# GpSimd's set-up behind the token gather: two disjoint zero memsets in place of one, and waits on own semaphores in place of three drains

## The chip, the cores and the metric

The kernel runs as one program on all 8 cores of one Trainium2 chip. A run's time is the device time in microseconds of the slowest core. The time before the change is the median of three runs, 179.89 us (179.22 to 182.76). One more execution was recorded by the hardware profiler on every core; its own time is 180.38 us, and the longest of its eight spans, that of core 6, is 178.6 us. In it the spans of the eight cores lie between 175.4 and 178.6 us. The cores exchange nothing during the run.

## The reference

The network is an early fusion of an image stream and a text stream, followed by two blocks over the joined sequence:

- image (`tok`): four samples of 512 tokens with 64 channels in two signals; attention within a signal and between the signals. With the gains `alpha` and `gamma` of zero only the cross part counts, but the gains are inputs and are applied.
- text (`txt`): 77 tokens per sample. `x = item_emb[item_seq] + pos_emb`, a gather of rows of a table of 100,001 rows by the token numbers, and then four transformer layers (layer norm, 8-head causal attention with a padding mask, a feed-forward block of 512 with bias `b1`), and a last layer norm.
- the two are joined to 589 rows of 128; then a block of linear causal attention, and a block of softmax attention followed by 8 gated experts.

What matters here is how the text stream begins:

```
x = item_emb[item_seq] + pos_emb[None, :s, :]
mask = causal | (attention_mask == 0)
for l in range(L):
    h = layer_norm(x, ln1_g[l], ln1_b[l])
    ... scores = where(mask, -inf, scores) ...
    x = x + gelu(h2 @ W1[l] + b1[l]) @ W2[l] + b2[l]
```

## The kernel before, in words

Two cores share one sample; both compute its attention keys and values, and each its own half of the later rows. Each of the five engines has a hand-written program: a list of steps in a fixed order, with the text steps woven into the image steps by a table (`TEXT_AFTER`). No scheduler moves anything at run time: an engine executes its list from front to back and stands still wherever a semaphore that a step waits for has not come. TensorE's list also holds `KEEP_WARM` matmuls on a zero tile between the steps.

SyncE issues the loads in a fixed order (`load`, L421). The first ten come at once: image weights and inputs, constants, position rows, the first text weights, row parameters, the mask row `pad` (spread to 77 partitions), the bias `txt_b1`, and `mix`. Then SyncE waits for `embedded`, the semaphore of the token gather, and issues the rest (text weights from `txt_w` L421 on, linear block, experts). ScalarE's queue loads the token numbers.

GpSimd (the code calls it `pool`) begins with memsets. At L467 it waits for the token numbers and starts the gather of 77 rows as an indirect DMA, which lands in `tx`. Behind it come memsets: `tv`, then all of `tones` to zero (L472), then a drain (L473), then the two parts of `tones` that must be one (L474, L475), and seven further memsets up to `ones_col` (L482). `tones` holds, for the two heads of a group, columns of ones in one block and zeros in the other. After this the step list begins:

- `text_mask` (L538): waits for the loads of `pad` and of the constants, copies the identity to bf16 (`identb`, L541), turns the mask row into 0 or -1e30 (L542), drains (L543), adds the causal mask (L544, `tmaskb`).
- `text_bias` (L546): waits for the load of `txt_b1`, rounds it to a high half (L548, named b_high in the trace), spreads columns of the identity (`picked`, L549), drains (L550), and subtracts to get the low half (L551, b_low in the trace).
- `t_turn1` of layer 0 (L566): waits for the sum of embedding and position rows, adds a bias row (L569, `tx_res`), waits for the variance `tx_ve`, and raises it to the power -1/2 (L486, `tx_rs`).

VectorE's step `embed` (L1383) waits for the gather, adds the position rows (L1387), and forms mean and variance (`moments`, to `tx_ve` at L1377). When GpSimd has written `tx_rs`, VectorE normalises the rows to `tx_n` (L1445), and TensorE turns them (L609). That is where text layer 0 starts on TensorE; the matmuls of the image scores and of the other text steps have line L612.

The drains at L473, L543 and L550 stand between an instruction and one that reads or overwrites what it wrote, on the same engine. Further drains stand in later steps of GpSimd (`prepare`, `lin_project`, `split`, `y`).

Of the kernel before, what the change touches and what calls it, by code (L numbers as in the profile page):

```python
# [18 lines left out]
ALU = mybir.AluOpType  # L19
# [9 lines left out]
NEG = -1.0e30  # L29
# [9 lines left out]
LAYERS, HEADS, HD, FF = 4, 8, 16, 512  # L39
# [145 lines left out]
def fusion_kernel(nc, A, out_img, out_txt):  # L185
    ctx = ExitStack()
    with ctx:
        def sb(name, shape, dt=F32):
            return ctx.enter_context(nc.sbuf_tensor(name, shape, dt))
# [11 lines left out]
        pad = sb("pad", [TXT, TXT])  # L201
        txt_w = sb("txt_w", [P, LAYERS, NTW])
        txt_b1 = sb("txt_b1", [P, P])
        b1_high = sb("b1_high", [P, P], F32R)
# [12 lines left out]
        def const(name, width, rows_=P):  # L217
            return cst[0:rows_, CONST[name]:CONST[name] + width]
# [81 lines left out]
        tones = sb("tones", [TXT, 2, 2 * HD])  # L300
# [82 lines left out]
        S = {}  # L383
        for n in ("""in_tok in_tokv in_const in_masks in_idx in_pos in_pad in_mix in_b1 in_cols in_rows0 in_rows in_txth0 in_txtw0 in_txtw1 in_txtw2 in_txtw3 in_lin in_ffn in_w1 in_w2 warm_ready embedded
                  zeroed prepared b1_split
                  projected qk_high k_spread v_copied qk_ready score max_done row_full row_done st_full exp_done pv_full tok_out
                  tok_stat lin_rate lin_norm lt_full lt_done kq_full lin_exp lk_done lq_done v_full v_done kt_full kt_done qbd a_full masked o_full on_done
                  state_full sbd ot_full ot_done y_lin resid f_rate f_norm
                  ft_full ft_done kv_full kv_done q_full q_bd q_sq ssq_full rq_done k_sq k_rate k_norm fkt_full fkt_done
                  fs_full f_max f_exp f_prob fpt_full fpt_done fo_full fo_done y_full y_done w1_split y_split wo_done gate_w_full gate_w_done   # L390
                  g_full g_shift g_exp g_ready gt_full gt_done gs_full gs_done up_full gelu down_full res_full res_done hid_gated gs_used acc_done fin_full fin_done fin_copied stored
                  t_sum t_stat t_rate t_norm t_res t_n1 t_h1 t_kv t_q t_qs t_ks t_vs t_s t_sh t_e t_pt t_pTa t_pTb t_pv t_ctx  t_o t_n2 t_h2 t_f1 t_g t_f2
                         x_pe x_act x_dve x_pool""").split():
            S[n] = ctx.enter_context(nc.semaphore(n))
# [6 lines left out]
            pool="rates head_queries f_rates key_rates query_rates".split())  # L401
# [54 lines left out]
        def _(pool):  # L456
# [12 lines left out]
                in_offset=bass.IndirectOffsetOnAxis(ap=tok_idx[:, 0:1].bitcast(U32), axis=0),  # L469
            ).then_inc(S["embedded"], 16)  # L470
            pool.memset(tv[:, :, :], 0.0)
            pool.memset(tones[:, :, :], 0.0)  # L472
            pool.drain()  # L473
            pool.memset(tones[:, 0, 0:HD], 1.0)  # L474
            pool.memset(tones[:, 1, HD:2 * HD], 1.0)  # L475
            pool.memset(xv[:, :, LV:LVA], 1.0)
# [61 lines left out]
            def text_mask(_):  # L538
                pool.wait_ge(S["in_pad"], 16)
                pool.wait_ge(S["in_const"], 16)  # L540
                pool.tensor_copy(identb[:, :], ident)  # L541
                pool.tensor_scalar(pad[:, :], pad[:, :], 0.0, NEG, ALU.is_equal, ALU.mult)  # L542
                pool.drain()  # L543
                pool.tensor_tensor(tmaskb[:, :], pad[:, :], const("tmask", TXT, TXT), ALU.add).then_inc(S["prepared"], 1)  # L544

            def text_bias(_):  # L546
                pool.wait_ge(S["in_b1"], 16)
                pool.tensor_copy(b1_high[:, :], txt_b1[:, :])  # L548
                pool.tensor_copy(picked[:, :, :], ident[:, 0:KT * LAYERS].unsqueeze(2).broadcast_to([P, KT * LAYERS, TXT]))  # L549
                pool.drain()  # L550
                pool.tensor_tensor(b1_low[:, :], txt_b1[:, :], b1_high[:, :].bitcast(F32), ALU.subtract).then_inc(S["b1_split"], 1)  # L551

            def prepare(_):
# [44 lines left out]
            def x_f_rates(_):  # L598
                pool.wait_ge(*x_at("dve", "query_lengths"))
                power(xrq[0:FH * OWNT, :], xrq[0:FH * OWNT, :], 1, FH * OWNT).then_inc(S["x_pool"], 1)  # L600

            run("pool", dict(prepare=prepare, split=split, y=y, text_mask=text_mask, text_bias=text_bias, values=values, lin_scores=lin_scores, lin_project=lin_project, f_squares=f_squares, f_query_rates=f_query_rates, t_turn1=t_turn1, t_turn2=t_turn2,
                     x_norm=x_norm, x_scores=x_scores, x_f_norm=x_f_norm, x_f_lengths=x_f_lengths, x_f_rates=x_f_rates))


        @block.tensor
        def _(pe):
# [22 lines left out]
            def project(_):  # L630
                pe.wait_ge(S["warm_ready"], 1)
                set_spare(5, UNITS_A * (CH + 1), 512 - UNITS_A * (CH + 1))
                keep_warm(18, start=True)
                pe.wait_ge(S["in_tok"], 32)
                for k in range(2):
                    product(ps[:, (0, 4)[k], :], tok_w[:, k * P:(k + 1) * P], xT[:, :]).then_inc(S["projected"], 1)
                pe.wait_ge(S["in_tokv"], 16)
                for half in range(2):
                    for t in range(2):
                        j = 2 * half + t  # L640
                        mm = product(ps[:, 2 + half, t * 256:(t + 1) * 256], xT[:, j * P:(j + 1) * P], tok_w[:, 2 * P:4 * P])
                    mm.then_inc(S["projected"], 1)
# [79 lines left out]
            def lin_turn_keys(_):  # L722
                pe.wait_ge(S["lk_done"], 2)
                pe.wait_ge(S["v_done"], 2)
                pe.wait_ge(S["lq_done"], 2)
                set_spare(1, 0, 512)
                for i in range(TT):
                    mm = transpose(ps[:, 0, i * P:(i + 1) * P], lk[:, i * P:(i + 1) * P])
                mm.then_inc(S["kt_full"], 1)
# [76 lines left out]
            def f_query(_):  # L806

                transpose(ps[:, 3, NOWN:NOWN + P], ffn_w[:, FW["o"]:FW["o"] + D])
                product(ps[:, 3, 0:NOWN], ffn_w[:, FW["q"]:FW["q"] + D],
                        fT[:, :].rearrange("p (t c) -> p t c", t=TT)[:, :, 0:OWN]).then_inc(S["q_full"], 1)  # L810
# [1031 lines left out]
```

## Time and profile before

| | before |
|---|---|
| median of 3 runs | 179.89 us (179.22 to 182.76) |
| the profiled execution, its own time | 180.38 us |
| its longest span (core 6) | 178.6 us |
| TensorE busy on core 6 | 162.7 us (91%) |
| VectorE | 100.0 us (56%) |
| ScalarE | 74.1 us (41%) |
| GpSimd | 50.1 us (28%) |
| chain that ended last | PE 64%, VectorE 13%, issue 8%, ScalarE 6%, GpSimd 5% |

A span runs from a core's first to its last instruction; the run's time also holds what lies around it, 180.38 - 178.6 = 1.78 us here. Busy time is that of an engine's own instructions; waiting, drains and the issue of DMAs are not in it. "Issue" in the chain of waits is time in which an engine stood still without a releaser that the profile knows. The granted clock is given as a share of TensorE's full 2.4 GHz, 0.50 being 1.2 GHz.

### The profile page before, as it was taken

What the parts mean: (1) busy time and instruction counts of PE and PEld (TensorE: products, weight loads), DVE (VectorE), ACT (ScalarE), POOL (GpSimd) and SP (SyncE); (2) the same over time, 40 slices, a digit from 0 to 9 for tenths busy, and PEclk for the clock granted to TensorE, in tenths of its full rate; (3) what the DMA queues carried; (4) which work ended last, traced back from release to release, by engine and by line L of the source; (5) the groups of instructions that cost most, each with busy time, mean ns of one, the idle gap of its engine ahead of it and who ended that gap; (6) DMA issues with size and microseconds to landing.
All of it is one profiled execution on the core that took longest, in us unless ns stands there. A gap on an engine that the chain in (4) does not pass through costs nothing.

```text
span 178.6 us, 3187 instructions; the slowest of 8 cores (175.4 to 178.6 us)
## 1 busy us (share of the span) xinstructions
PE 162.7 (91%) x1168; PEld 124.7 (70%) x1174; DVE 100.0 (56%) x272; ACT 74.1 (41%) x162; POOL 50.1 (28%) x91
## 2 busy tenths in 40 slices
PE   7984999999999979799999996999889998999993
PEld 5652778987899645677677875656765587888881
DVE  3294767287642882634868455636565234866442
ACT  2250135845267545062321156541444295333430
POOL 7056002110073142201050524360120488451000
PEclk9999699999999999957999999999999999999999
DMA  5659998980000000000000000000000000000001
GB/s 129 123 154 260 331 305 199 358 299 29 0 6 2 0 0 0 4 0 0 2 4 0 4 0 0 0 0 4 0 2 4 0 0 0 0 4 0 2 0 34
DMA packets 5435, 10.06 MB, mean 56 GB/s; under 512 B 1171, under 2 KB 2260, under 8 KB 5420
## 3 DMA queue, kind: packets, MB, share of 16 engines
q1 hardware_dynamic: 5156, 9.78, 18.5%
q8 instruction: 9, 0.15, 0.4%
q10 hardware_dynamic: 232, 0.04, 0.3%
q0 software_dynamic: 32, 0.04, 0.1%
q14 instruction: 6, 0.05, 0.1%
HBM read 9.71 MB, written 0.15 MB: 55 GB/s over the span
## 4 chain that ended last, share of the span: by engine, by line
PE 64%; DVE 13%; issue 8%; ACT 6%; POOL 5%; DVEq 2%; POOLq 1%
PE ps L612 57%; PE ps L609 6%; ACT L1148 1%; DVE la L1464 1%; POOL tx_rs L486 1%; POOLq L473 1%; DVE nmax L1413 1%; DVE ts L1625 1%; DVE tok_o L1431 1%; POOL picked L549 1%; DVEq L1624 1%; DVE tx_n L1445 1%; DVE xl L1445 1%; DVE tnm L1623 1%; ACT fqbd L1211 1%
## 5 line engine op out<-in xcount | busy, mean ns | idle before, releaser
L612 PE MATMUL ps<-warm 128*128 128x252 bf16 (+2 forms) x114 | 22.3, 322 | 1.7 <-POOL warm L457 1.3
L1259 ACT ACTIVATE hid<-ps,cols 128x296 f32<-128x296 f32 x32 | 13.8, 506 | 11.0 <-PE ps L612 10.9
L612 PE MATMUL ps<-hid,w 128*128 128x296 f32 x64 | 17.2, 414 | 0.5 <-DVE hid L1571 0.5
L612 PEld LDWEIGHTS ps<-warm 128*128 128x128 bf16 x120 | 12.4, 110 | 7.3 <-issue 2.7
L612 PEld LDWEIGHTS ps<-v_tok,probT 128*128 128x128 f32 x128 | 15.9, 192 | 1.1 <-ACT probT L1171 0.8
L612 PE MATMUL ps<-v_tok,probT 128*128 128x65 f32 x128 | 16.3, 271 | 0.2 <-DVE tok_o L1431 0.2
L1571 DVE TENSOR_TENSOR hid<-ps,hid 128x296 f32<-128x296 f32 x28 | 11.1, 458 | 7.7 <-PE ps L612 7.4
L612 PEld LDWEIGHTS ps<-hid,w 128*128 128x128 f32 x64 | 11.7, 190 | 3.7 <-DVE hid L1571 0.7
L1171 ACT ACTIVATE probT<-ps 128x512 f32<-128x512 f32 x16 | 9.2, 590 | 10.7 <-PE ps L612 10.7
L1148 ACT ACT_TABLE_LOAD x9 | 11.5, 1283 | 0.2
L1413 DVE TENSOR_REDUCE nmax<-ps 128x1 f32<-128x512 f32 x16 | 10.7, 684 | 0.4 <-PE ps L612 0.3
L612 PE MATMUL ps<-y_high,w_high 128*128 128x296 f32 x28 | 9.7, 345 | 0.0
L575 POOL TENSOR_TENSOR tx_res<-tx,rows 77x128 f32<-77x128 f32 x4 | 1.8, 453 | 27.9 <-DVE tx L1647 27.9
L530 POOL TENSOR_TENSOR w_low<-w,w_high 128x512 fp32r<-128x512 f32 x7 | 8.9, 1277 | 1.0
L612 PEld LDWEIGHTS ps<-lv,la 128*128 128x128 f32 x64 | 8.2, 192 | 0.3
L612 PEld LDWEIGHTS ps<-thT,txt_w 128*128 128x128 f32 x48 | 7.5, 226 | 1.3 <-issue 0.8
L612 PE MATMUL ps<-y_high,w_low 128*128 128x296 f32 x28 | 8.4, 299 | 0.0
L612 PE MATMUL ps<-y_low,w_high 128*128 128x296 f32 x28 | 8.3, 298 | 0.0
L612 PE MATMUL ps<-kbd,qT 128*128 128x512 f32 x16 | 7.4, 482 | 0.7 <-DVE nmax L1413 0.7
L612 PE MATMUL ps<-thT,txt_w 128*128 128x77 f32 x48 | 7.8, 307 | 0.2 <-ACT thT L1301 0.2
L612 PE MATMUL ps<-lv,la 128*128 128x65 f32 x64 | 7.9, 269 | 0.0
L612 PE MATMUL ps<-q2T,kbd 128*128 128x256 f32 x32 | 7.7, 321 | 0.0
(312 smaller groups left out, 351.8 us busy)
## 6 DMA issues: line engine op xcount, KB each, us to landing
w<-in_w SPq DMA_DIRECT2D x16, 256.0 KB, 12.7
txt_w<-in_txt_w SPq DMA_DIRECT2D x3, 768.0 KB, 11.6
lin_w<-in_lin_w SPq DMA_DIRECT2D x1, 640.0 KB, 9.3
txt_w<-in_txt_w SPq DMA_DIRECT2D x1, 512.0 KB, 3.3
rows<-in_rows SPq DMA_DIRECT2D x1, 308.0 KB
ffn_w<-in_ffn_w SPq DMA_DIRECT2D x1, 260.0 KB, 10.9
tok_w<-in_tok_w SPq DMA_DIRECT2D x2, 128.0 KB, 3.5
xT<-in_xT SPq DMA_DIRECT2D x1, 256.0 KB, 2.9
```

Of the source, the lines that this page charges most:

```text
L473: pool.drain()
L486: return pool.tensor_tensor(dst, src, neghalf[0:rows_, 0:n], ALU.pow)
L530: pool.tensor_tensor(w1_low[:, e, :], w1[:, e, :], w1_high[:, e % 3, :].bitcast(F32), ALU.subtract).then_inc(S["w1_split"], 1)
L575: pool.tensor_tensor(tx_res[:, :], tx[:, :], row("b2", l), ALU.add).then_inc(S["t_res"], 1)
L609: return pe.transpose(dst, src, cst[0:rows_in, CONST["ident"]:CONST["ident"] + rows_in])
L612: return pe.matmul(dst, lhsT, rhs, start=start, stop=stop, skip_group_check=True)
L1148: act.activation(unused[:, k:k + 1], nothing[:, :], function)
L1171: act.activation(probT[:, u % 3, :, :, :], ps[:, 2 + u % 2, :].rearrange("p (k t l) -> p k t l", k=2, t=2), ACT.Exp, scale=DQ ** -0.5).the ...
L1259: act.activation(hid[:, e % 2, f, :], ps[:, (0, 1, TA, TB)[f], 0:NALL], ACT.Gelu_apprx_tanh, bias=col("eb", e * EK + f)).then_inc(S["gelu" ...
L1413: dve.tensor_reduce(nmax[:, i, c:c + 1], ps[:, u % 2, :], AX.X, ALU.max, negate=True).then_inc(S["max_done"], 1)
L1445: return dve.scalar_tensor_tensor(dst, x, mean, rate.broadcast_to([n, D]), ALU.subtract, ALU.mult)
L1571: dve.tensor_tensor(hid[:, e % 2, f, :], ps[:, 4 + e % 2, 0:NALL], hid[:, e % 2, f, :], ALU.mult).then_inc(S["hid_gated"], 1)
```

## The change

Three places of GpSimd's program are written anew; no other engine's program is touched.

1. The zero memset over all of `tones` becomes two memsets over the two blocks that stay zero, and the drain behind it is gone: the four memsets of `tones` no longer overlap.
2. In `text_mask` the scaling of `pad` increments a semaphore of its own, `pad_scaled`, and GpSimd waits for that in place of the drain.
3. In `text_bias` the rounding to the high half increments `b1_rounded`, and GpSimd waits for that ahead of the subtraction in place of the drain behind `picked`.

```diff
-                  fs_full f_max f_exp f_prob fpt_full fpt_done fo_full fo_done y_full y_done w1_split y_split wo_done gate_w_full gate_w_done 
+                  pad_scaled b1_rounded fs_full f_max f_exp f_prob fpt_full fpt_done fo_full fo_done y_full y_done w1_split y_split wo_done gate_w_full gate_w_done 
...
             pool.memset(tv[:, :, :], 0.0)
-            pool.memset(tones[:, :, :], 0.0)
-            pool.drain()
+            pool.memset(tones[:, 0, HD:2 * HD], 0.0)
+            pool.memset(tones[:, 1, 0:HD], 0.0)
             pool.memset(tones[:, 0, 0:HD], 1.0)
             pool.memset(tones[:, 1, HD:2 * HD], 1.0)
...
                 pool.tensor_copy(identb[:, :], ident)
-                pool.tensor_scalar(pad[:, :], pad[:, :], 0.0, NEG, ALU.is_equal, ALU.mult)
-                pool.drain()
+                pool.tensor_scalar(pad[:, :], pad[:, :], 0.0, NEG, ALU.is_equal, ALU.mult).then_inc(S["pad_scaled"], 1)
+                pool.wait_ge(S["pad_scaled"], 1)
                 pool.tensor_tensor(tmaskb[:, :], pad[:, :], const("tmask", TXT, TXT), ALU.add).then_inc(S["prepared"], 1)
...
-                pool.tensor_copy(b1_high[:, :], txt_b1[:, :])
+                pool.tensor_copy(b1_high[:, :], txt_b1[:, :]).then_inc(S["b1_rounded"], 1)
                 pool.tensor_copy(picked[:, :, :], ident[:, 0:KT * LAYERS].unsqueeze(2).broadcast_to([P, KT * LAYERS, TXT]))
-                pool.drain()
+                pool.wait_ge(S["b1_rounded"], 1)
                 pool.tensor_tensor(b1_low[:, :], txt_b1[:, :], b1_high[:, :].bitcast(F32), ALU.subtract).then_inc(S["b1_split"], 1)
```

The order of instructions on the engines shows the same. On GpSimd, from the gather on, with the semaphores waited for in brackets:

```order
 L467 DMA tx<-in_item_emb,tok_idx 77x128 [waits in_idx]
 L471 MEMSET tv 77x256
-L472 MEMSET tones 77x64
+L472 MEMSET tones 77x16
+L473 MEMSET tones 77x16
 L474 MEMSET tones 77x16
 L475 MEMSET tones 77x16
```

One memset more stands there, and drains, which are not listed, fall away. Further on in the same list, in the steps `text_mask`, `text_bias` and `t_turn1` (b_high and b_low are the halves of the bias):

```order
 L542 TENSOR_SCALAR pad<-pad 77x77
-L544 TENSOR_TENSOR tmaskb<-pad,cst 77x77
+L544 TENSOR_TENSOR tmaskb<-pad,cst 77x77 [waits pad_scaled]
 L548 CAST b_high<-txt_b 128x128 [waits in_b1]
 L549 CAST picked<-cst 128x1232
-L551 TENSOR_TENSOR b_low<-txt_b,b_high 128x128
+L551 TENSOR_TENSOR b_low<-txt_b,b_high 128x128 [waits b1_rounded]
 L569 TENSOR_TENSOR tx_res<-tx,rows 77x128 [waits in_rows0,t_sum]
 L486 TENSOR_TENSOR tx_rs<-tx_ve,neghalf 77x1 [waits t_stat]
```

Nothing changes its place; two instructions gain a wait on GpSimd's own semaphores.

## Rows read from the trace of the kernel before

**Rows 1.** Chain of waits, core 6, 4 to 17 us: start us, us, what

```profile
4.65 5.88 issue
15.91 0.56 POOL tx_rs L486
```

**Rows 2.** Timeline of GpSimd, core 6: start us, us, engine line op out<-in [idle before]

```profile
10.53 0.11 POOL L474 MEMSET tones<- 77x16 f32 x1 [5.88 <-issue]
11.98 0.28 POOL L541 CAST identb<-cst 128x128 bf16<-128x128 f32 x1
13.17 0.34 POOL L544 TENSOR_TENSOR tmaskb<-pad,cst 77x77 bf16<-77x77 f32 x1 [0.15 <-issue]
13.70 1.21 POOL L549 CAST picked<-cst 128x1232 fp32r<-128x1232 f32 x1
15.05 0.45 POOL L551 TENSOR_TENSOR b_low<-txt_b,b_high 128x128 fp32r<-128x128 f32 x1
15.88 0.58 POOL L486 TENSOR_TENSOR tx_rs<-tx_ve,neghalf 77x1 f32<-77x1 f32 x1
```

**Rows 3.** Timeline of SyncE's DMA issues, core 6, same columns

```profile
3.86 0.35 SPq L421 DMA_DIRECT2D pad<-in_pad  x1
4.26 0.35 SPq L421 DMA_DIRECT2D txt_b<-in_txt_b  x1
10.40 0.33 SPq L421 DMA_DIRECT2D txt_w<-in_txt_w  x1
```

**Rows 4.** DMA issues, core 6: out<-in, engine, op, count, KB, us from issue to landing

```profile
txt_b<-in_txt_b SPq DMA_DIRECT2D x1, 64.0 KB, 6.4
tx<-in_item_emb,tok_idx POOLq DMA_INDIRECT x1, 7.4
```

**Rows 5.** Timeline of VectorE, core 6

```profile
12.34 0.29 DVE L1387 TENSOR_TENSOR tx<-tx,pos 77x128 f32<-77x128 f32 x1
13.34 0.15 DVE L1377 TENSOR_SCALAR tx_ve<-tx_mv 77x1 f32<-77x1 f32 x1
16.49 0.35 DVE L1445 SCALAR_TENSOR_TENSOR tx_n<-tx,tx_mv,tx_rs 77x128 f32<-77x128 f32 x1 [2.40 <-POOL tx_rs L486]
```

**Rows 6.** Timeline of TensorE, first text transpose on cores 0, 1, 4, 5, 6, in that order

```profile
17.81 0.29 PE L609 MATMUL ps<-cst,tx_n 77*128 77x77 f32 x1 [3.94 <-DVE tx_n L1445]
16.83 0.29 PE L609 MATMUL ps<-cst,tx_n 77*128 77x77 f32 x1 [1.95 <-DVE tx_n L1445]
17.42 0.28 PE L609 MATMUL ps<-cst,tx_n 77*128 77x77 f32 x1 [2.30 <-DVE tx_n L1445]
17.44 0.39 PE L609 MATMUL ps<-cst,tx_n 77*128 77x77 f32 x1 [2.87 <-DVE tx_n L1445]
16.90 0.28 PE L609 MATMUL ps<-cst,tx_n 77*128 77x77 f32 x1 [2.19 <-DVE tx_n L1445]
```

**Rows 7.** Cores: span and mean granted TensorE clock

```profile
core 0: 177.0 us, clock 0.990
core 1: 176.0 us, clock 0.990
...
core 3: 178.2 us, clock 0.968
core 4: 175.4 us, clock 1.000
core 5: 178.0 us, clock 0.979
core 6: 178.6 us, clock 0.969
```

**Rows 8.** Windows, core 6: us; busy PE, PEld, DVE, ACT, POOL; PEclk; DMA share, GB/s

```profile
17.00:21.00 4.00, 4.00 (x18) 3.06 (x19) 3.15 (x6) 0.90 (x3) 0.00 (x0) 0.57 0.87 286
75.00:82.00 7.00, 6.78 (x32) 4.30 (x33) 2.53 (x6) 3.81 (x6) 0.54 (x1) 0.52 0.00 0
```

**Rows 9.** Timeline of VectorE, core 1

```profile
12.42 0.38 DVE L1387 TENSOR_TENSOR tx<-tx,pos 77x128 f32<-77x128 f32 x1
```

## The prediction

> **What bounds the kernel now.** I read four views: the chain of waits, to see whether GpSimd's start is on the path to the end; GpSimd's own timeline; the landings of the loads that it waits for; and the first text transpose on several cores beside their spans, to see what a later or earlier start is worth at the end.
>
> The chain runs through GpSimd from the gather to `tx_rs`, and its longest piece there is 5.88 us of "issue" in front of L474 [rows 1, 2]. That is the drain. It ends when the gather ends: the gather is issued at 3.01 us (10.41 less its 7.4 us to landing), SyncE, which waits for the gather's semaphore, goes on at 10.40, and GpSimd at 10.53 [rows 2 to 4]. So the drain, meant for a memset of 0.16 us, holds everything behind it until the gathered rows are in. Then nothing on GpSimd waits for anything but 0.15 us at L544 and 0.14 us at L551 (13.70 + 1.21 = 14.91 to 15.05), the two other drains [rows 2]. VectorE has the variance ready at 13.34 + 0.15 = 13.49 and then waits for `tx_rs` until 16.49, and TensorE's first text transpose starts at 16.90, after 2.19 us of idleness [rows 5, 6]; TensorE has nothing to do from 14.71 on.
>
> What a shift of that transpose is worth: span less its start is 177.0 - 17.81 = 159.2 on core 0 and 176.0 - 16.83 = 159.2 on core 1 [rows 6, 7]. The two start 0.98 us apart, behind idle times of 3.94 and 1.95 us, and end 1.0 us apart. From the transpose on, the program is one fixed length, and a start moved by some time moves the end by the same. Three cores differ, and in all three the granted clock says why: core 4, at 1.000 throughout, takes 175.4 - 17.42 = 158.0; core 5 takes 160.6, core 6 161.7, at means of 0.979 and 0.969 [rows 6, 7]. On core 6 the clock falls from 2.4 GHz to 1.2 GHz in two stretches, one inside 17 to 21 us (mean 0.57) and one inside 75 to 82 us (0.52) [rows 8]. Against core 4 the early stretch costs 159.2 - 158.0 = 1.2 us, the late one 161.7 - 159.2 = 2.5 us.
>
> **The change part by part.** *The drain at L473 and the memsets.* One memset becomes two; GpSimd starts these every 0.05 us (10.53, and L541 only 1.45 us and nine memsets later, the wide ones included) [rows 2], so the cost is 0.05 us where nobody waits. Without the drain the nine memsets follow at 4.65 us and end near 6.1 us, hidden behind the gather [rows 1, 2].
>
> *What holds GpSimd next.* `text_mask` waits for the load of `pad`, which no instruction in this trace is seen waiting for. Its bounds: not before 6.1, when the memsets end, and not after 11.98, since `identb` started there without a wait [rows 2]. Between them stands its neighbour: `txt_b1` is issued 0.40 us after `pad` on the same queue and lands at 4.26 + 6.4 = 10.66 [rows 3, 4]. That is the nearest row, so I take `pad` at 10.26, earlier by the spacing of the two issues, and `identb` at 10.3: 11.98 - 10.3 = 1.68 us earlier. Of the drain's 5.88 us under a third comes back and the load takes the rest. `txt_b1` itself is not late: b_high comes behind `tmaskb`, at 13.17 + 0.3 - 1.7 = 11.8, after 10.66.
>
> *The wait on `pad_scaled`* takes the place of a gap of 0.15 us, and it is for the instruction just before it. A hand-over through a semaphore takes 16.49 - (15.88 + 0.58) = 0.03 us from GpSimd to VectorE [rows 2, 5]; so it costs between 0.03 and 0.15, and I take 0.15, no gain. *The wait on `b1_rounded`* is for an instruction 1.21 us back, long done: the gap of 0.14 us before L551 goes.
>
> *Sum on GpSimd:* 1.68 + 0.14 = 1.82 us. `tx_rs` starts at 14.06, after the variance at 13.49, and ends at 14.64, when VectorE has been free since 16.49 - 2.40 = 14.09, so nothing else holds it [rows 2, 5]. The transpose moves from 16.90 to 15.08. TensorE is free at 14.71, so 1.82 of the 2.19 us fit, and 0.37 us of idleness stays [rows 6]. By the bounds of `pad` the gain is between 0.14 and 2.19 us, capped by TensorE's own work.
>
> *The clock.* The early stretch on core 6 followed TensorE's 2.19 us of idleness [rows 6, 8]. With 0.37 us left I take it as gone: 1.2 us. Core 4 idled 2.30 us and kept its clock, so idleness alone does not decide, and the bounds are 0 and 1.2.
>
> *The slowest core.* Core 6: 178.6 - 1.82 - 1.2 = 175.6. Core 3, at a clock like core 6's, the same way: 178.2 - 3.0 = 175.2. Core 5 idles longest of the slow ones, 2.87 us, so 1.05 us stays; keeping its slow stretch it comes to 178.0 - 1.8 = 176.2. I take 176.0. With the 1.78 us around the span of the profiled execution (180.38 - 178.6) that is 177.8. The median of the runs is 179.89, 0.49 us under the profiled one, which would make it 177.3; I put **177.5**, between the two.
>
> **A rule that speaks against it.** While `pad` was scaled on GpSimd, VectorE's add of embedding and positions took 0.38 us on core 1, against 0.29 on core 6 [rows 5, 9]: neighbours cost 0.09 us. The Trainium skill ("SBUF — State Buffer", section "SBUF: two separate sides") says that VectorE instructions with two SBUF inputs and GpSimd instructions that read SBUF exclude each other for the whole instruction. By that rule, `picked`, moved to about 12.0 to 13.2, would hold back VectorE's add at 12.34 by some 0.9 us, and the sum would be rival 2's.
>
> **Rivals.**
>
> 1. *The text starts 1.82 us earlier, the slow clock stays* (0.17). For it: core 1 idled 1.95 us, less than core 4, and lost its clock for a while (mean 0.990) [rows 6, 7]; the amount of idleness is not the whole condition. 180.38 - 1.82 = 178.6, from the median 178.1.
> 2. *VectorE's add waits for `picked`* (0.06). `picked` would run from 13.70 - 1.68 = 12.02 to 13.23; an add held from 12.34 to 13.23 makes the variance ready 0.89 us later, at 14.38, and `tx_rs` starts 0.3 us after 14.06. The forecast plus 0.3: 177.8. Against it: rows 5 and 9 show 0.09 us. This is the mechanism that the SBUF page would have.
> 3. *The change doesn't do what it says* (0.08): GpSimd's reads of SBUF stay shut behind the gather, or the 5.88 us were something other than the drain. The gap then moves to `identb`, and the text starts 0 to 0.14 us earlier: 179.8. The Trainium skill ("GPSIMD Engine Reference", section "Instruction dispatch") gives a hidden load of code at the first call of a fresh function, about 6 us with no visible instruction. Against it: GpSimd goes on 0.13 us after SyncE does, and memsets had run before [rows 2, 3].
> 4. *More than forecast* (0.18): `pad` lands early enough for all of TensorE's 2.19 us, and the late stretch of slow clock falls on no core. Cores 3 and 6 then need 2.5 us less, and core 0 sets the end, at 177.0 - 2.19 = 174.8, or core 5, if it gets back some of the 160.6 - 158.0 = 2.6 us that its clock cost; with 1.78 - 0.49 = 1.29 around it, 176.1, and up to 0.5 less for core 0's own early stretch: about 175.6 to 176.1.
> 5. *Slower than before* (0.06): the late stretch falls on a core that keeps its early one. Such stretches are not tied to a core: with everything shifted, a lull at another moment can meet them. Core 5 would be at 178.0 - 1.8 + 2.5 = 178.7, so 180.5 against 180.38; it decides when the gain on that core is under 2.5 us. Against it: one core in four had the late stretch.
>
> **The numbers.** The forecast has 0.45, rivals 1 to 5 the rest. The range goes from 175.6, rival 4's lower end, to 179.8, rival 3: it leaves out rival 5, the part of rival 3 without any gain, and the extremes of rival 4, some 0.15 together. About 2% (3.6 us) is what can be told from no change: faster means below 176.3, which only rival 4 and the luckiest draws of the forecast reach, 0.20. Slower means above 183.5, beyond rival 5's own 180.5, so it takes a further stretch of slow clock, 0.03. The remaining 0.77 is within 2%.
>
> **What would show it.** Right: memsets run through from 4.6 to about 6 us; `identb` starts behind a visible wait for the load of `pad`, near 10.2; no gap before b_low; `tx_rs` near 14.1 and L609 near 15.1 on core 6; span less L609's start at 158.0 to 159.2, or 2.5 more where a late stretch shows. Wrong: `identb` still directly behind the gather's landing (rival 3); VectorE's add later than 12.4 or longer than 0.4 us (rival 2); the clock at 0.5 behind a TensorE that no longer idles (rival 1). The forecast also fails if TensorE meets a new wait before the 60th microsecond that takes the 1.8 us back, for example for a load of weights, which all are issued where they were.

## The result, and the profile after

Over 20 runs of each the median went from 179.87 to 178.86 us (176.53 to 180.28); the ratio to before is 0.990, with a 95% interval from 0.987 to 0.993. The kernel is faster by 1.0%, within the 2% that count as no change. Forecast were 177.5 us, 1.3% less than before: the sign was right, the size too large. (Ratios here leave out executions in which a core or a die was disturbed; medians hold all runs.)

The profiled execution after took 180.28 us; it is the longest of the 20. Its cores, span and mean granted clock, against [rows 7]:

```profile
core 0: 172.0 us, clock 0.999
core 1: 172.8 us, clock 1.000
core 2: 178.5 us, clock 0.969
core 3: 173.5 us, clock 1.000
core 4: 175.4 us, clock 0.990
core 5: 173.6 us, clock 0.996
core 6: 173.4 us, clock 1.000
core 7: 175.0 us, clock 0.990
```

Seven of eight cores ended between 172.0 and 175.4 us, where before no core was under 175.4; and one core, at a clock of 0.969, took 178.5, which sets the time of the run. So the gain is on the cores, and most of it is missing from the time. The other runs are of the same kind: in 15 of the 20 some core has a mean clock under 0.983, and the median over the 20 runs of the slowest core's span is 177.05 us.

GpSimd on core 6, from the memsets of `tones` to `tx_rs` (start, us, instruction, idle before it), against [rows 2]:

```profile
4.74 0.13 POOL L475 MEMSET tones<- 77x16 f32 x1
...
6.10 0.09 POOL L482 MEMSET ones_col<- 128x1 f32 x1
10.04 0.29 POOL L541 CAST identb<-cst 128x128 bf16<-128x128 f32 x1 [3.85 <-DMA pad<-in_pad]
10.42 0.54 POOL L542 TENSOR_SCALAR pad<-pad 77x77 f32<-77x77 f32 x1
11.04 0.34 POOL L544 TENSOR_TENSOR tmaskb<-pad,cst 77x77 bf16<-77x77 f32 x1
...
11.57 1.21 POOL L549 CAST picked<-cst 128x1232 fp32r<-128x1232 f32 x1
12.75 0.45 POOL L551 TENSOR_TENSOR b_low<-txt_b,b_high 128x128 fp32r<-128x128 f32 x1
13.43 0.45 POOL L569 TENSOR_TENSOR tx_res<-tx,rows 77x128 f32<-77x128 f32 x1 [0.22 <-DVE tx L1387]
14.29 0.59 POOL L486 TENSOR_TENSOR tx_rs<-tx_ve,neghalf 77x1 f32<-77x1 f32 x1 [0.41 <-DVE tx_ve L1377]
```

The gap of 5.88 us is gone and the memsets end at 6.2. The next wait is the load of the mask row, 3.85 us, until 10.04. Then GpSimd runs without a gap to the end of b_low at 13.20, and after that waits twice for VectorE, which it did not do here before. The reason stands in VectorE's timeline on the same core, against [rows 5]:

```profile
10.49 1.29 DVE L1413 TENSOR_REDUCE nmax<-ps 128x1 f32<-128x512 f32 x2
11.81 1.54 DVE L1387 TENSOR_TENSOR tx<-tx,pos 77x128 f32<-77x128 f32 x1
...
14.06 0.15 DVE L1377 TENSOR_SCALAR tx_ve<-tx_mv 77x1 f32<-77x1 f32 x1
```

The add of embedding and positions took 1.54 us where it took 0.29. It began while `picked` ran and ended at 13.35, 0.15 us behind b_low. It took 1.34 and 1.60 us on cores 3 and 5, and 0.29 on the other five. Neither `picked` nor b_low ran beside it on those five. On core 4 it ran wholly beside the scaling of the mask row (L542), which reads SBUF too, and was not held:

```profile
12.14 0.54 POOL L542 TENSOR_SCALAR pad<-pad 77x77 f32<-77x77 f32 x1
12.37 0.29 DVE L1387 TENSOR_TENSOR tx<-tx,pos 77x128 f32<-77x128 f32 x1
```

On core 6, VectorE's next `nmax` came late too, and TensorE waited 1.42 us for that instead of for `tx_n` (timeline of TensorE, core 6, against [rows 6]):

```profile
14.95 0.47 PE L612 MATMUL ps<-kbd,qT 128*128 128x512 f32 x1 [1.42 <-DVE nmax L1413]
15.31 0.29 PE L609 MATMUL ps<-cst,tx_n 77*128 77x77 f32 x1
```

Core 2, which set the time, near its slow stretch: TensorE's timeline, and a window with the columns of [rows 8].

```profile
71.63 0.51 PE L612 MATMUL ps<-txt_w,tcT 128*77 128x128 f32 x2 [0.89 <-DVE tcT L1643]
...
72.00:82.00 10.00, 10.00 (x46) 7.44 (x46) 3.71 (x10) 3.81 (x6) 0.99 (x2) 0.50 0.00 0
```

After an idle time of 0.89 us in text layer 2 the clock fell to 1.2 GHz for ten microseconds. The text transposes of cores 0, 2 and 3, in that order:

```profile
14.01 0.29 PE L609 MATMUL ps<-cst,tx_n 77*128 77x77 f32 x1
16.30 0.29 PE L609 MATMUL ps<-cst,tx_n 77*128 77x77 f32 x1
15.43 0.29 PE L609 MATMUL ps<-cst,tx_n 77*128 77x77 f32 x1
```

On core 2 the rest took 178.5 - 16.3 = 162.2 us; on cores 0 and 3 it took 158.0 and 158.1. The late stretch cost core 2 4.2 us.

### The profile page after: what moved, and what is told of

Its sections match the earlier page's. It is cut to its first block, busy times and chain, and to the rows that moved or that the text cites. A ratio compares the mean times of both kernels' runs of the same rounds, so it can differ in the third digit from the quotient of the medians.

```text
span 178.5 us, 3191 instructions; the slowest of 8 cores (172.0 to 178.5 us)
## 1 busy us (share of the span) xinstructions
PE 165.3 (93%) x1174; PEld 125.8 (70%) x1174; DVE 99.9 (56%) x272; ACT 74.1 (42%) x162; POOL 50.0 (28%) x92
## 4 chain that ended last, share of the span: by engine, by line
PE 63%; DVE 16%; ACT 8%; issue 4%; DVEq 3%; DMA 3%; POOL 1%; SPq 0%; ACTq 0%; POOLq 0%
PE ps L612 57%; PE ps L609 6%; ACT L1148 3%; DMA xT<-in_xT 3%; DVE nmax L1413 2%; DVE la L1464 1%; DVE tkbd L1611 1%; DVE ts L1625 1%; DVE kbd L1398 1%; DVEq L1624 1%; DVE tok_o L1431 1%; POOL tx_rs L486 1%; ACT probT L1171 1%; DVE xl L1445 1%; DVEq L1388 1%
## 5 line engine op out<-in xcount | busy, mean ns | idle before, releaser
L612 PE MATMUL ps<-warm 128*128 128x252 bf16 (+2 forms) x120 | 23.8, 321 | 1.3 <-POOL warm L457 1.3
L612 PE MATMUL ps<-v_tok,probT 128*128 128x65 f32 x128 | 16.3, 271 | 0.3 <-DVE tok_o L1431 0.2
L1148 ACT ACT_TABLE_LOAD x9 | 11.5, 1283 | 0.2
L612 PEld LDWEIGHTS ps<-lv,la 128*128 128x128 f32 x64 | 9.8, 226 | 0.3
L612 PE MATMUL ps<-lv,la 128*128 128x65 f32 x64 | 9.5, 304 | 0.0
L612 PEld LDWEIGHTS ps<-thT,txt_w 128*128 128x128 f32 x48 | 7.0, 215 | 1.4 <-issue 0.8
L1647 DVE TENSOR_TENSOR tx<-ps,tx_res 77x128 f32<-77x128 f32 x8 | 2.3, 286 | 9.0 <-PE ps L612 9.0
```

The source lines that it names most:

```text
L612: return pe.matmul(dst, lhsT, rhs, start=start, stop=stop, skip_group_check=True)
L1148: act.activation(unused[:, k:k + 1], nothing[:, :], function)
L1647: dve.tensor_tensor(tx[:, :], ps[0:TXT, bank, 0:D], tx_res[:, :], ALU.add).then_inc(S["t_sum"], 1)
```

## The experiments

Theory A, formed from these rows: the drain at L473 waited for the gather and is the whole of the change; what came instead is the mask row's load, and then VectorE's add, shut out by GpSimd's reads; and the slowest core is set by stretches of slow clock, of which the change removes the early one and not the late one. The rivals stand in the expectations. Each run is timed against the kernel before on the same chip; the medians of before there were 179.99 us (for the two parts alone, `picked` moved and the mask row first) and 180.07 us (for the drain elsewhere and the filled kernels).

**One part alone: only the memsets.**

```diff
-            pool.memset(tones[:, :, :], 0.0)
-            pool.drain()
+            pool.memset(tones[:, 0, HD:2 * HD], 0.0)
+            pool.memset(tones[:, 1, 0:HD], 0.0)
```

> Only the first of the three edits: the disjoint memsets without the drain at L473; the drains in the mask and bias set-up stay. Theory A (a GpSimd drain waits for the gather in flight; only the first drain had anything to wait for, since the mask's scaling ends at about the time at which the gather lands): the same 1.0% as the whole change, ratio to before 0.988 to 0.993; GpSimd has small gaps of 0.1 to 0.2 us before tmaskb and b_low and no long one. Rival B (the gain needs the own semaphores, because the drain at L543 becomes the one that waits for the gather): tmaskb starts 0.1 us after the gather's landing on all cores with a gap of 0.5 us or more, tx_rs 0.5 to 1 us later than in the whole change, ratio 0.995 to 1.0.

Measured: median 179.00 us, ratio 0.993 (0.990 to 0.997), at the edge of what theory A gave. GpSimd on core 5, and VectorE's add there (last row):

```profile
10.68 0.54 POOL L542 TENSOR_SCALAR pad<-pad 77x77 f32<-77x77 f32 x1
11.45 0.35 POOL L544 TENSOR_TENSOR tmaskb<-pad,cst 77x77 bf16<-77x77 f32 x1 [0.23 <-issue]
...
11.98 1.21 POOL L549 CAST picked<-cst 128x1232 fp32r<-128x1232 f32 x1
13.35 0.45 POOL L551 TENSOR_TENSOR b_low<-txt_b,b_high 128x128 fp32r<-128x128 f32 x1
...
11.77 1.57 DVE L1387 TENSOR_TENSOR tx<-tx,pos 77x128 f32<-77x128 f32 x1
```

The remaining drains cost 0.23 us before tmaskb (0.08 us with the own semaphore, 10.42 + 0.54 to 11.04 above) and 0.16 before b_low; the gather had landed by then. Rival B falls by these rows: no gap of 0.5 us stands before tmaskb. The first edit alone gives most of the gain; the intervals of this run and of the whole change (0.987 to 0.993) overlap, so whether anything is missing can't be told from the times. The rows show something more. Here the long add ended at 13.34, in the gap behind `picked` (13.19 to 13.35); in the whole change, where b_low follows `picked` without a gap, it ended behind b_low. The drain let VectorE in one instruction earlier; core 7 of this run shows the same.

**The other part alone: only the semaphores** (the drain at L473 and the memset of before are back).

> Only the second and third edit: own semaphores in mask and bias set-up, the drain at L473 stays. Theory A: the gap of 5 to 6 us behind the memset of tones is still there and ends 0.13 us after the gather's landing; GpSimd then saves 0.1 to 0.3 us (the two gaps before tmaskb and b_low), ratio 0.997 to 1.001. Rival B (the drains in the set-up are what costs): ratio 0.988 to 0.993 and the long gap shorter.

Measured: 179.79 us, ratio 0.997 (0.994 to 1.000). On core 1 the gap is there in full, 6.15 us, and ends 0.13 us behind SyncE's first issue after the gather (11.16):

```profile
11.29 0.11 POOL L474 MEMSET tones<- 77x16 f32 x1 [6.15 <-issue]
```

As theory A had it. A small gain from the semaphores, up to some 0.6%, is neither shown nor excluded, so "the whole of the change" in theory A is right for the long gap and open for the last few tenths of a per cent.

**What the drain waits for.** In the kernel with the mask row's load first (below), one drain is put in front of the mask set-up, far from the memsets of `tones`.

```diff
                 pool.wait_ge(S["in_pad"], 16)
                 pool.wait_ge(S["in_const"], 16)
+                pool.drain()
                 pool.tensor_copy(identb[:, :], ident)
```

> The whole change, the loads of mask row and bias issued first, and one drain put in front of the mask set-up (behind its two waits), far behind the memsets of tones. Theory A (a drain on GpSimd waits for the gather in flight, whatever instruction stands before it): identb starts 0.1 to 0.2 us after SyncE goes on behind the gather, at 8.5 to 11.5 us, on every core, although the mask row is there at 6.5 to 8.2 us. Rival (a drain waits only for the engine's own earlier instructions, and the long gap behind the memset of tones was something else): identb starts at 6.5 to 8.3 us.

Measured (one run, 177.89 us): core 1, where the gather landed first, and core 6, where it landed last; SyncE's first issue behind the gather, and GpSimd's `identb`:

```profile
7.32 0.33 SPq L421 DMA_DIRECT2D txt_w<-in_txt_w  x1
7.46 0.29 POOL L542 CAST identb<-cst 128x128 bf16<-128x128 f32 x1 [1.23 <-issue]
...
12.18 0.33 SPq L421 DMA_DIRECT2D txt_w<-in_txt_w  x1
12.33 0.37 POOL L542 CAST identb<-cst 128x128 bf16<-128x128 f32 x1 [5.05 <-issue]
```

0.14 to 0.15 us behind SyncE on all eight cores, whether the gather took until 7.3 or 12.2. A drain on GpSimd waits here for the indirect DMA that GpSimd started, whatever stands before it. (My range of 8.5 to 11.5 us for the start was too narrow, since the gather landed between 7.3 and 12.2.)

**Is the long add GpSimd's doing?** `picked` is moved into the time in which GpSimd waits for the mask row anyway.

```diff
+                pool.wait_ge(S["in_const"], 16)
+                pool.tensor_copy(identb[:, :], ident)
+                pool.tensor_copy(picked[:, :, :], ident[:, 0:KT * LAYERS].unsqueeze(2).broadcast_to([P, KT * LAYERS, TXT]))
                 pool.wait_ge(S["in_pad"], 16)
-                pool.wait_ge(S["in_const"], 16)
-                pool.tensor_copy(identb[:, :], ident)
...
                 pool.tensor_copy(b1_high[:, :], txt_b1[:, :]).then_inc(S["b1_rounded"], 1)
-                pool.tensor_copy(picked[:, :, :], ident[:, 0:KT * LAYERS].unsqueeze(2).broadcast_to([P, KT * LAYERS, TXT]))
                 pool.wait_ge(S["b1_rounded"], 1)
```

> The whole change, and the copy picked (1.21 us) moved ahead of the wait for the mask row, so that it runs while GpSimd waits anyway; behind the mask row stand then only 0.3 + 0.6 + 0.3 + 0.3 + 0.5 us. Theory A (VectorE's add of embedding and positions is shut out while GpSimd reads SBUF without a break, by picked and b_low): the add takes 0.29 to 0.45 us on every core instead of 1.3 to 1.6 on three of eight, tx_rs starts 0.2 us behind the variance on nearly all cores, the text transpose starts with less than 0.3 us of idleness on at least six of eight cores; cores without a slow-clock stretch need 172.0 to 172.8 us instead of 172.0 to 173.6; ratio to before 0.980 to 0.990. Rival B (the long add is something else, such as the late gather or the DMA traffic then): the add still takes over 1 us on two or more cores, and the ratio is that of the whole change, 0.987 to 0.993.

Measured: the longest add is now that of core 4, which again ended 0.15 us behind b_low (11.30 to 11.76):

```profile
11.39 0.52 DVE L1387 TENSOR_TENSOR tx<-tx,pos 77x128 f32<-77x128 f32 x1
```

The other seven lie between 0.29 and 0.38 us, and TensorE's transpose starts at 13.40 to 14.96. Seven cores ended at 171.4 to 173.1 us, all at a clock of 1.000; the eighth took 176.1 at 0.969. The median of six runs is 178.11 us (174.78 to 178.45), a ratio of medians of 0.990, without an interval. The add behaved as theory A said, but for core 4, whose 0.52 us lies over the expected 0.45. The time lies at the end of the expected range; in the profile that is the one core in the late stretch. Only one of the six runs had no core at a clock of 0.968 or 0.969, and took 174.78 us.

**Is the mask row the next bound?**

```diff
             load("in_const", cst[:, 0:CONST["c01"]], A["consts"][:, 0:CONST["c01"]])
+            load("in_pad", pad[:, :], A["pad"].partition_broadcast(TXT))
+            load("in_b1", txt_b1[:, :], A["txt_b1"])
             load("in_pos", pos[:, :], A["pos"])
...
-            load("in_pad", pad[:, :], A["pad"].partition_broadcast(TXT))
-            load("in_b1", txt_b1[:, :], A["txt_b1"])
```

> The whole change, and SyncE issues the loads of the mask row and of the bias ahead of the position rows, the first text weights and the row parameters instead of behind them. Theory A (after the change the landing of the mask row is what GpSimd waits for next, at 8.6 to 11.8 us): the mask row lands 1 to 3 us earlier on all cores, set-up is done before the variance is ready, the long adds of VectorE disappear, and the text starts at the variance; ratio 0.980 to 0.990. Rival B (the loads that come behind now land later, the position rows or the text weights, and the text waits for them instead): VectorE's add waits for the position rows, or the first text matmuls for the weights, and the ratio is 0.990 to 1.0.

Measured: `identb` starts at 6.5 to 8.2 us instead of 8.6 to 11.8, the add takes 0.29 us on all eight cores, and the transpose starts at 13.87 to 14.84, behind the variance. Seven cores end at 171.9 to 172.8 us. Core 1, which started its text at 14.19, is alone at a clock of 0.970:

```profile
core 1: 176.5 us, clock 0.970
...
70.00:81.00 11.00, 11.00 (x53) 8.44 (x53) 4.21 (x10) 3.81 (x6) 0.99 (x2) 0.53 0.00 0
```

The median of seven runs is 178.27 us (174.32 to 194.04), a ratio of medians of 0.990; the one run without a slow core took 174.32. So the mask row was the next bound, no wait for the position rows or the weights, as rival B would have it, appears before the text starts, and yet the time stayed where it was.

**The late stretch.** The idle time of 0.89 us (0.90 on a few cores) is the same on every core and in every kernel so far. Four matmuls on the zero tile fill it, in the kernel before, in the changed one, and in the one with the mask row first:

```diff
-('t_turn2', 2): 3, ('f_kv', 0): 2,
+('t_turn2', 2): 3, ('t_out', 2): 7, ('f_kv', 0): 2,
```

> The kernel before, with four more matmuls on the zero tile (1,792 columns, about 0.8 us) in TensorE's list ahead of the output projection of text layer 2, where TensorE idles 0.89 us for VectorE's tcT on every core near 70 us. Theory A (the late stretch at 1.2 GHz, which begins 0.5 to 2.5 us behind that idle time and costs the core that it meets 2.5 to 4 us, sets the slowest core in most runs): no core shows a stretch between 65 and 85 us, the slowest core is at most 177.5 us, ratio to before 0.982 to 0.992. Rival C (the late stretch has another cause, such as the light matmuls before it): still one core in eight with a clock of 0.97 and a ratio of 0.995 to 1.005.

> The whole change, and the same four matmuls. Theory A (without the late stretch the change shows what it gives: text transpose earlier by 1.0 to 3.7 us on each core, and the early stretch of 1.1 us gone on most): slowest core 173.5 to 175.5 us, ratio to before 0.970 to 0.980, and to the filled kernel before about 0.985. Rival C: the ratio of the change alone, 0.987 to 0.993, and single cores at a clock of 0.97.

> The whole change, the loads of mask row and bias issued first, and the same four matmuls. Theory A: all eight cores between 171.8 and 173.0 us at a clock of 1.000, time 174.3 to 174.9, ratio 0.967 to 0.973. Rival C: one core in eight at 176 to 177 us, time about 178, ratio 0.985 to 0.99.

| kernel | median, us | ratio to before (95%) | slowest core of the profile |
|---|---|---|---|
| before, filled | 179.29 (12 runs) | 0.999 (0.994 to 1.004) | 177.4 |
| changed, filled | 177.70 (13 runs) | 0.983 (0.978 to 0.988) | 175.9 |
| changed, mask row first, filled | 174.64 (6 runs, 174.41 to 174.79) | 0.975 (0.970 to 0.980) | 173.0 |

TensorE behind the filled place in the third kernel (core 5), and the extremes of its cores:

```profile
68.88 0.93 PE L612 MATMUL ps<-warm 128*128 128x512 bf16 x4
70.21 0.45 PE L612 MATMUL ps<-txt_w,tcT 128*77 128x128 f32 x2 [0.18 <-DVE tcT L1643]
...
core 4: 171.9 us, clock 1.000
core 5: 173.0 us, clock 1.000
```

The idle time fell to 0.18 us, and no core of the three profiled executions has a slow stretch between 65 and 85 us (none of 24 cores; without the fill it was 7 of 56). In the third kernel the six runs lie within 0.4 us, where without the fill (the two kernels of the sections above) 2 of 13 runs were free of a slow core. That speaks for the place and against rival C; whether it is the idle time or the columns that count was not tried apart. Something else is left: in five of the 13 runs of the changed, filled kernel two neighbouring cores (4 and 5, or 6 and 7) took 176.6 to 178.0 us at clocks of 0.960 to 0.964. None of these runs has a trace, so where they lost their clock stays open.

For the filled kernel before my expected ratio was wrong: 0.999 lies in the range of rival C, and only the trace tells the two apart. The early stretch sets its slowest core then (core 4, the window of 17 to 24 us, with a clock of 0.59):

```profile
core 4: 177.4 us, clock 0.978
...
17.00:24.00 7.00, 6.66 (x29) 4.80 (x30) 5.15 (x10) 1.24 (x4) 0.00 (x0) 0.59 0.98 285
```

and in the changed, filled kernel core 4, where the mask row still came late (`identb` at 12.13, TensorE idle for 1.96 us before the transpose), keeps it as well; that kernel missed its range of 0.970 to 0.980 too. The third kernel's time came as expected, and its ratio lies just over the expected 0.967 to 0.973. In the profiles either repair alone leaves the slowest core to the other stretch. With the place filled, the change takes the ratio from 0.999 to 0.983, 1.6%, near the expected 0.985 (to the kernel before it is 1.7%, and whether that is over 2% the interval leaves open); by the medians, which hold the five runs above, it is 0.9%. All three together are worth 2.5%, the fastest kernel of this study.

## Why the prediction was right, and where not

- **The drain waits for the gather, and is what the change removes.** Right, and shown by the drain put elsewhere. The rival with hidden code loading, for which the Trainium skill ("GPSIMD Engine Reference", section "Instruction dispatch") had a duration of about 6 us, falls: the gap moved with the gather, from 1.23 to 5.05 us, and ended each time behind its landing.
- **The mask row holds GpSimd next, from 10.3 us.** Right in place and, on core 6, in size: 10.04. Over the cores `identb` started at 8.57 to 11.76 us, so that core 6 came so near is in part luck. On cores 0, 1 and 2 the set-up was done before VectorE had finished its add, and GpSimd was not what the text waited for at all; on the two where the row came last (4 and 7) TensorE idled 1.58 and 1.97 us and the early slow stretch stayed.
- **The semaphores.** `pad_scaled` was put at no gain and gave 0.07 us (a gap of 0.15 before, 0.08 now); with `b1_rounded` the gap of 0.14 went, as forecast.
- **"So nothing else holds it".** Wrong, and this is the step on GpSimd that failed. On core 6 the variance was ready at 14.21, not 13.49, and `tx_rs` started at 14.29 instead of the forecast 14.06, the transpose at 15.31 instead of 15.08. The rival for it had a chance of 0.06 and a price of 0.3 us; it came on three of eight cores. What I set against it, 0.09 us between [rows 5] and [rows 9], tells which of two instructions came first, and not what a neighbour costs. On core 1 the scaling of the mask row (L542) began 0.01 us ahead of the add, at 12.41, and the add took 0.38 us. On core 6 the add began 0.01 us ahead, and the scaling was the one that grew, to 0.67 us where it took 0.54 on the other cores:

```profile
12.35 0.67 POOL L542 TENSOR_SCALAR pad<-pad 77x77 f32<-77x77 f32 x1
```

In the change, `picked` was under way when the add came. The add waited out not only `picked` but also b_low, when that followed without a gap, and took 1.34 to 1.60 us in all. I had set aside the rule of the Trainium skill ("SBUF — State Buffer", section "SBUF: two separate sides") by which the two engines exclude each other for whole instructions. For `picked` and b_low the trace agrees; beside the 0.54 us of L542 on core 4 it does not.

- **From the transpose on, one fixed length.** Right: 158.0 to 158.1 us on the cores at full clock, and 159.1 and 159.2 with the early stretch, as read from [rows 6, 7].
- **The early stretch goes with the idle time.** Right in direction. In the profile it stayed on the two cores with 1.58 and 1.97 us and went on six; core 6 did not come down to 0.37 us but idled 1.42 us, for `nmax`, and kept its clock. In the ten profiled executions of this study the early stretch shows on 21 of 80 cores, and each of these had idled 1.53 us or more just before it; ten others that had idled 1.59 to 2.92 us kept 2.4 GHz. Over all runs the change makes the stretch rarer and does not remove it: of the core spans in the 20 runs, 37 of 160 have a clock of 0.983 to 0.993, where core 0 of [rows 7], with the early stretch alone, had 0.990. In the runs of the kernel before that were timed beside the experiments it is 149 of 368, and with the mask row first, filled or not, none of 104.
- **The slowest core.** This term was mis-sized, and it is what took the rest of the gain. I carried the late stretch along on the cores where I had seen it, at 2.5 us, and came to 176.0; measured is a median of 177.05 over the 20 runs. That is 1.05 of the 1.36 us between forecast and time. The other 0.3 is what I took off the 1.78 us around the span, which are 1.8 in the runs. The late stretch is not bound to the cores where I saw it: in the seven profiled executions without the fill it shows on 7 of 56 cores. In the profile after it cost core 2 4.2 us, because it lasted ten microseconds there instead of seven. At 2.5 us core 2 would still have ended at 176.8, since its add came only at 14.05, behind `nmax`, and its transpose at 16.30. Up to 5.2 us off a core that is not in the stretch do not move a time that is the maximum over eight.
- **The range.** That 178.86 lies in it is in part luck: its upper end, 179.8, came from rival 3, whose mechanism did not come, while the late stretch on another core, which rival 5 had, was left outside.

## What to carry to other kernels

A drain on GpSimd can wait for a DMA that GpSimd has started, so look at what is in flight behind it and not at the instruction it was written for. After removing a wait, price the neighbours anew at their new times: here a load that had been covered became visible, and a copy that had run while VectorE waited shut VectorE out of its own add. Where the time is the slowest of many cores, first ask what makes single cores slow; a gain on each core shows only when that is gone.

## What the runs showed of the hardware that I had not expected

- A drain on GpSimd ended 0.12 to 0.15 us behind the release of SyncE by the same gather, on each of eight cores and at two places in the program, with waits of 1.2 to 6.8 us.
- VectorE's add with two operands in SBUF was held for 1.3 to 1.6 us by GpSimd's copy of 128x1232 and what followed it without a gap; a memset of 128x512 that ran beside the same add for all its length left it at 0.29 us (core 5 of the run with the semaphores only: 11.17 to 11.69, the add 11.27 to 11.56), and so did the scaling of the mask row on core 4 after.
- TensorE's clock fell from 2.4 to 1.2 GHz behind an idle time of only 0.89 us, on 7 of 56 cores and not on the others with the same idle time, and stayed low for seven to ten microseconds while TensorE was busy (10.00 of 10 us on core 2 after).
